# Six small table loads held back behind the first layer's weights, and the id lists moved to another queue

## What was changed

Before its six table loads GpSimd waits until the fourth chunk of the first layer's weights has landed. The second and third id lists are issued on ScalarE's queue behind the first, and no longer on SyncE's. The second batch's transposed input is issued behind the first weights of layer 1, where it was issued right behind the weights of layer 0; the weights of layer 1 therefore stand two small issues and one input earlier in SyncE's order.

```diff
@@ SyncE @@
                     sp.dma_start(xbt[:, 0, :], one(x_t, 0)).then_inc(xt_in[0], 16)
                     for k in range(KT):
                         sp.dma_start(w0_raw[:, k, :], w0_t[:, k, :]).then_inc(w0_in[k], 16)
-                    sp.dma_start(xbt[:, 1, :], one(x_t, 1)).then_inc(xt_in[1], 16)
                     sp.wait_ge(ids_in, 16)
                     first_input(0, 0, first=True)
                     for at in (0, 1):
                         sp.dma_start(b0[RANK:RANK + 1, at, :], bias0).then_inc(bias_in, 16)
-                    sp.dma_start(ids[:, 1, :], ids1).then_inc(other_ids_in, 16)
-                    sp.dma_start(ids[:, 2, :], ids2).then_inc(other_ids_in, 16)
                     sp.dma_start(ident[:, :], ident_in).then_inc(ident_in_place, 16)
                     sp.wait_ge(other_ids_in, 32)
                     second_weights(0, 0, first=True)
+                    sp.dma_start(xbt[:, 1, :], one(x_t, 1)).then_inc(xt_in[1], 16)
                     first_input(0, 1, first=True)
@@ GpSimd @@
                     nc.gpsimd.memset(neg_half[:, :], -0.5)
+                    pool.wait_ge(w0_in[KT - 1], 16)
                     pool.dma_start(len_i[:, :], lens.partition_broadcast(P)).then_inc(tables_in, 16)
                     pool.dma_start(freq[:, :], inv_freq.partition_broadcast(P)).then_inc(tables_in, 16)
                     pool.dma_start(tab_i[:, :], table).then_inc(tables_in, 16)
@@ ScalarE @@
                     act.dma_start(ids[:, 0, :], ids0).then_inc(ids_in, 16)
+                    act.dma_start(ids[:, 1, :], ids1).then_inc(other_ids_in, 16)
+                    act.dma_start(ids[:, 2, :], ids2).then_inc(other_ids_in, 16)
```

## What the kernel has to compute

```python
x = x + (x @ W.T + b + (x @ A0[id0]) @ B0[id0] * 2)      # layer 0: shared weights, a LoRA adapter per batch
x = x + x @ weight[id1].T                                # layer 1: 512x512 weights gathered per batch
x = x + (x @ B2[id2].T) @ A2[id2].T                      # layer 2: low rank, gathered per batch
# layer 3: 32 query heads, 8 key heads of 128; RMS norm and rotary embedding of q and k;
# softmax over 512 cached keys (gathered by a page table, masked by lens) and 128 new ones
x = x + attention(x, Wq, Wk, Wv, Wo, q_norm_w, k_norm_w, k_cache, v_cache, table, lens)
```

## Baseline

| what | before |
| --- | --- |
| median of three runs | 1156.43 us |
| the profiled execution, own time | 1151.94 us |
| its span | 1150.1 us |
| TensorE matmul busy | 1123.5 us (98%) |
| GpSimd busy | 475.6 us (41%) |
| chain that ended last, TensorE's share | 95% |
| data moved | 274.68 MB, mean 239 GB/s |

### Profiler output for the unedited kernel

One profiled execution on the slowest core, in us unless ns is written; L12 is line 12 of the kernel. 1 busy time (PEld: TensorE's weight loads), 2 busy tenths in 40 slices (PEclk: granted clock), 3 DMA queues, 4 the chain that ended last, 5 costly groups with the idle time before them and its releaser, 6 DMA issues.

```text
span 1150.1 us, 27364 instructions
## 1 busy us (share of the span) xinstructions
PE 1123.5 (98%) x6132; PEld 974.6 (85%) x6132; DVE 844.5 (73%) x2166; ACT 684.1 (59%) x1917; POOL 475.6 (41%) x570
## 2 busy tenths in 40 slices
PE   6999799999999999999999999999999999999998
PEld 3655688898888988988989889888898898898987
DVE  2235677787887878777778878788787777777773
ACT  2223556666666666666666666666666666666663
POOL 7761344434444433444434443444443344333330
PEclk9999799999999999999999999999999999999999
DMA  6674488778787787877878877778777788777773
GB/s 183 218 272 135 149 245 257 242 250 257 245 270 244 238 261 244 272 248 239 258 250 257 258 243 249 257 247 271 244 237 264 247 264 249 227 239 230 246 239 107
DMA packets 124297, 274.68 MB, mean 239 GB/s; under 512 B 13561, under 2 KB 78201, under 8 KB 123259
## 3 DMA queue, kind: packets, MB, share of 16 engines
q1 hardware_dynamic: 77704, 192.31, 47.7%
q10 hardware_dynamic: 35426, 45.49, 16.0%
q0 software_dynamic: 11152, 36.72, 11.7%
HBM read 185.61 MB, written 88.87 MB: 239 GB/s over the span
## 4 chain that ended last, share of the span: by engine, by line
PE 95%; DVE 1%; ACT 1%; DMA 1%; issue 1%; POOL 0%; SPq 0%; ACTq 0%; DVEq 0%; POOLq 0%
PE ps_o L972 23%; PE ps_q L907 15%; PE ps_kv L907 8%; PE ps_s L807 7%; PE ps_s L809 7%; PE ps_s L808 7%; PE ps_o L807 5%; PE ps_o L809 5%; PE ps_o L808 5%; PE ps_l L839 3%; PE ps_q L936 2%; PE ps_x L928 2%; PE ps_t L801 1%; PE ps_h L825 1%; PE ps_l L807 1%
## 5 line engine op out<-in xcount | busy, mean ns | idle before, releaser
L727 ACT ACTIVATE prob<-prob,low 128x640 f32<-128x640 f32 x256 | 210.1, 826 | 133.2 <-DVE low L1235 133.2
L1235 DVE CUSTOM_DVE_ANT_0 prob<-ps_s,mask,q_gain 128x640 f32<-128x640 f32 x256 | 215.7, 880 | 36.7 <-PE ps_s L809 36.7
L972 PE MATMUL ps_o<-prob_t,v_raw 128*128 128x256 f32 x992 | 234.6, 379 | 0.0
L1259 DVE STREAM_TRANSPOSE blocks<-prob 128x640 f32<-128x640 f32 x252 | 204.1, 829 | 1.9 <-ACT prob L732 1.8
L972 PEld LDWEIGHTS ps_o<-prob_t,v_raw 128*128 128x128 f32 x992 | 183.6, 190 | 22.5
L732 ACT ACTIVATE prob<-prob,inv 128x640 f32<-128x640 f32 x256 | 196.7, 816 | 0.0
L807 PE MATMUL ps_s<-kt_hi,qt_hi 128*128 (+1 forms) x512 | 172.1, 336 | 5.3 <-DVE kt_lo L1156 3.8
L907 PE MATMUL ps_q<-w_hi,x_s 128*128 (+1 forms) x512 | 171.5, 395 | 0.0
L809 PE MATMUL ps_s<-kt_hi,qt_lo 128*128 (+1 forms) x512 | 160.4, 313 | 0.0
L808 PE MATMUL ps_s<-kt_lo,qt_hi 128*128 (+1 forms) x512 | 160.3, 313 | 0.0
L680 ACT ACTIVATE ot_hi<-ps_o 128x256 fp32r<-128x256 f32 x128 | 49.1, 384 | 167.3 <-PE ps_o L972 160.5
(11 more groups left out here) (164 smaller groups left out, 2183.9 us busy)
## 6 DMA issues: line engine op xcount, KB each, us to landing
blocks_placed<-blocks SPq DMA_DIRECT2D x126, 640.0 KB, 3.7
prob_t<-blocks_placed ACTq DMA_DIRECT2D x126, 320.0 KB
prob_t<-blocks_placed SPq DMA_DIRECT2D x126, 320.0 KB
x_s<-xt_split SPq DMA_DIRECT2D x64, 512.0 KB
w_raw<-w_qkvo_dram SPq DMA_DIRECT2D x55, 320.0 KB
w<-w_t_dram SPq DMA_DIRECT2D x8, 1024.0 KB, 6.1
xt_split<-x3t ACTq DMA_DIRECT2D x8, 512.0 KB
w_raw<-w_qkvo_dram POOLq DMA_DIRECT2D x9, 320.0 KB, 5.0
```

Of the source, the lines that this page charges most:

```text
L727: nc.scalar.activation(prob[:, h, :], prob[:, h, :], ACT.Exp, bias=low[:, h:h + 1], scale=-1.0, accum_out=total[:, h:h + 1]).then_inc(exp_ ...
L972: mm = nc.tensor.matmul(ps_o[pair][:, 0:PAIR], v, turned_probs(c, pair), start=c == 0, stop=c == CH - 1)
L1235: nc.vector.tensor_tensor_reduce(out=prob[:, h, :], in0=ps_s[:, score_slot(h):score_slot(h) + KEYS], in1=mask[:, :], scale=q_gain[:, h:h + ...
L1259: nc.vector.transpose(blocks[:, h // 2, :, :, h % 2, :].rearrange("p j c q -> p c j q"), prob[:, h, :].rearrange("p (c j k) -> p c j k", c ...
```

## Timing with the edit

The edit hardly moved the run time (-0.4%).

The changed kernel took 1151.45 us (median of six runs, 1149.70 to 1153.66), beside 1157.14 us for the kernel before in the same runs (1154.76 to 1158.45). The ratio is 0.996, 95% interval 0.9942 to 0.9977: faster by 2.7 to 6.7 us. The profiled execution took 1151.38 us with a span of 1149.7 us.

What follows compares the result with a forecast made beforehand. The prediction took TensorE, 95% of the chain, to wait for layer 0's weights in the first 20 us. Waits of 1.4 us plus two half microseconds gave 1156.4 - 2.4 = 1154.0 us, range 1151.6 to 1156.6 us.

Steps and rivals of the forecast that it cites:

- the tables delay the weights: First 20 us: small pieces of GpSimd's tables share the engines with layer 0's weights, cutting transfers to 63, 84 and 90 GB/s.
- The size of this wait: Layer 0: TensorE stands 0.41 us before the second weight chunk and 0.98 us before the third, 1.4 us to save.
- The half microsecond for a first chunk that comes sooner: Start of layer 0: perhaps half a microsecond more saved if the first weight chunk comes sooner, about 1.9 us in all.
- The second half microsecond: TensorE running with fewer gaps: an extra half microsecond, included in the 2.4 us expected gain.
- the gain at the front would reach the end: Behind layer 0: TensorE is 95% of the chain, so nearly all of about 1.9 us should reach the end.
- the later tables would be free: Tables some 3 us later than 11.08 us cost nothing, since GpSimd waits 22.17 us for VectorE before attention.
- the earlier weights of layer 1 would count for nothing: Layer 1's weights come sooner, into empty slices from 11.25 to 13.5 us; TensorE did not wait for them, nothing counted.
- The second input did land late: Second batch's input lands behind a megabyte of layer 1's weights, while ScalarE would want it about 2 us sooner.
- The strongest way to a slower time: After 7 us tables, layer 1's weights and second input collide; input about 4 us late, 1159 us; slower had chance 0.08.

## Afterwards

### Why the change was faster, and by more than forecast

The main cause: the six table loads held up layer 0's weights, and the changed kernel lets the weights go first. With GpSimd's wait as the only edit the kernel took 1150.36 us, ratio 0.9958 (0.9942 to 0.9974) to the kernel before at 1155.65 us. With all the rest of the change and no wait it took 1155.46 us, ratio 1.0005. The later start of GpSimd's arithmetic is not what helps: held back with the loads left early, the kernel took 1155.29 us, ratio 0.9991 (0.9971 to 1.0011).

The forecast was 1154.0 us, 2.4 us less than before, with a range of 1151.6 to 1156.6 us. Measured were 1151.45 us beside 1157.14 us for the kernel before in the same runs: 5.7 us less (2.7 to 6.7 us). By the ratio that is 1151.8 us from the 1156.43 us that the forecast started from, so the outcome lies at the lower edge of the range.

How it works. The tables are 0.21 MB in small pieces. Issued from 1.5 us on, they run from 4 us on, among the weights. From 4 to 7 us GpSimd's queue moved only 0.01 to 0.02 MB in the five traces with early tables (the unchanged kernel twice, the new order alone, the loads issued twice, GpSimd's arithmetic held back), but its packets took 20.5% to 60.8% of the time of all 16 transfer engines, and SyncE's queue, which carries the weights, moved 0.30 to 0.39 MB. In the three traces with held-back tables (the changed kernel, the wait alone, the changed kernel with the second input early) it moved 0.94 to 1.00 MB in the same 3 us. From TensorE's first matmul to layer 0's low-rank product, which follows the last chunk, it took 6.2 to 10.1 us with early tables and 4.3 to 5.4 us with held-back ones. Of the Trainium skill, the page "DMA: Bandwidth & Descriptors", section "Issuing engines are not separate DMA queues", says that loads started by different engines run on the same 16 transfer engines and interleave. The trace agrees: loads of GpSimd's queue slow down those of SyncE's queue, by the numbers just given. The sharing of time is not the whole of it: in a second trace of the unchanged kernel the two queues together took only 68% of the engines' time from 4 to 7 us (20.5% and 47.4%), and the weights came later still. And with the table loads issued twice the kernel took 1156.85 us, ratio 1.0009 (0.9994 to 1.0024), no second loss of that size.

Point by point:

- That the tables delay the weights, and that TensorE waits for them, was right.
- The size of this wait was the term that went wrong. The sum counted 0.41 + 0.98 = 1.4 us of TensorE's waits, from one trace. The 0.41 us was no wait of the matmuls: it is idle time of the weight load into TensorE, while the matmul before still ran. In that trace the matmul of the second chunk starts 0.43 us after the one before, the same spacing as between the matmuls of one chunk:

```profile
7.42 0.63 PE L809 MATMUL ps_l<-w_hi,xbt_lo 128*128 128x512 f32 x1
7.85 0.69 PE L807 MATMUL ps_l<-w_hi,xbt_hi 128*128 128x512 f32 x1
```

- The 0.98 us was real there, but far too small for the usual execution. The second trace of the unchanged kernel, of an execution at 1155.06 us, shows a single wait of 4.32 us before the second chunk, with three chunks landing at about 11.3 us. The first trace was of an execution of 1151.94 us, below each of the six timed runs (1154.76 us and more). That could be read before the change was made: the profile was of a good execution, and a wait for a transfer is just what may be short in one. Between that second trace and the changed kernel's, the start of attention moves from 116.1 to 110.0 us, 6.1 us. The changed kernel then takes 1112.3 - 110.0 = 1002.3 us through attention where the unchanged one took 999.9 us, which leaves 3.6 us between their spans, 1153.3 and 1149.7 us.
- The half microsecond for a first chunk that comes sooner was wrong. ScalarE began it at 4.93 us in the first trace and at 5.22 us in the changed kernel's, and TensorE started at 6.43 and 6.72 us. The second half microsecond, for a TensorE with fewer gaps, cannot be judged: its matmuls went from 0.63 to 0.40 us at about 9.4 us in the changed kernel's trace, but not before 12 us in the two others with held-back tables. So the forecast had the direction from its mechanism, while two of its terms stood for nothing that happened, and the wait it left short outweighed them.
- That the gain at the front would reach the end fits the times, since the median fell by more than was forecast. From the first to the last of GpSimd's sums in attention, all eight traces take between 999.9 and 1003.7 us, and those with held-back tables (1000.6 to 1003.7 us) are no shorter. So no gain behind the front is seen; but this stretch varies by 3.8 us, nearly as much as the whole gain.
- That the later tables would be free was right, though they came 7.4 us later (18.49 against 11.08 us in the first trace) and not 3. GpSimd still waited 9.15 us for VectorE before its first work in attention. VectorE, which the prediction did not look at, waited 2.55 us for the tables, and its next work for the layers began only at 22.32 us, when ScalarE had made its input.
- That the earlier weights of layer 1 would count for nothing was right: with the new order alone the ratio was 1.0005.
- The second input did land late, and ScalarE waited 2.08 us for it. With that input back in its old place the kernel took 1150.07 us, ratio 0.9957; the changed kernel's is 0.996. No loss of the 1 us kind can be seen in the times.
- The strongest way to a slower time, 1159 us by a collision of tables, layer 1's weights and the second input, came only as that wait, not as a loss.

What stays open is how the median gain of about 5 us divides. The longest wait of the matmuls for weights was 0.98 to 4.32 us in the five traces with the tables early, and attention started at 109.5 to 116.1 us in them, at 110.0 to 111.1 us in the three with held-back tables. The earliest of all, 109.5 us, had early tables and a wait of 1.01 us, but matmuls of 0.40 us from about 12 us on. Eight traces are too few to give the weights and TensorE's speed each its part.

### What to carry to other kernels

Hold small loads that nothing needs soon behind the large one that everything waits for: here 0.21 MB in small pieces cost some 5 us of 1156 us, and one wait took that away. Before a wait is summed from one trace, put the profiled execution's time beside the timed runs; if it lies at the edge of them, the waits on transfers in it may be short or long for the kernel. And count as TensorE's wait only what stands idle before its matmuls: idle time of the weight load may lie under a running matmul. Moving an issue that no engine waits for, as here the weights of layer 1, brought nothing.

### What was not expected of the hardware

- With the tables early, the issue of a transfer on SyncE itself could stall: 3.01 us for the load of `a` in the second trace of the kernel before, 2.81 us for `a` with the tables issued twice, and 2.06 us for the load of `b` with the new order alone. In the other five traces the first load of `a` took 0.36 us and that of `b` 0.37 to 0.59 us. In that second trace the id lists and the weights of layer 1 were issued 3.2 us later than in the first. The three traces with such a stall are those in which TensorE waited 3.17 to 4.32 us for weights; in the two with early tables and no stall it waited 0.98 and 1.01 us. That the stall and the late weights have one cause is not shown.
- When TensorE's matmuls became faster differed between executions. In the changed kernel, after matmuls without a gap from 6.72 us, they went from 0.63 to 0.40 us at about 9.4 us; with the second input early, after as gapless a start from 6.67 us, not before 12 us. The profile's granted clock does not show this step: it reads 1.00 from 5 to 15 us in both. After the pauses around 12 to 16 us it fell to 0.66 in the 15 to 20 us stretch of both, between the levels of 1.2 and 2.4 GHz, and it was back at 1.00 in the next.
